# A Fourier layer with group norm: the second transform on four array quadrants, five of sixteen normalisations on ScalarE, loops written out

### Which function is being tuned?

```python
x_ft = jnp.fft.rfft2(x, axes=(-2, -1))
top = jnp.einsum('bixy,ioxy->boxy', x_ft[:, :, :MX, :MY], w1)        # MX = MY = 16
bot = jnp.einsum('bixy,ioxy->boxy', x_ft[:, :, H - MX:, :MY], w2)
out_ft = jnp.zeros((B, C, H, W // 2 + 1), dtype=x_ft.dtype)
out_ft = out_ft.at[:, :, :MX, :MY].set(top)
out_ft = out_ft.at[:, :, H - MX:, :MY].set(bot)
x_spec = jnp.fft.irfft2(out_ft, s=(H, W), axes=(-2, -1))
x_loc = jnp.einsum('oi,bixy->boxy', conv_w, x) + conv_b[None, :, None, None]
h = jax.nn.gelu(x_spec + x_loc + x, approximate=False)
g = h.reshape(B, GROUPS, C // GROUPS, H, W)
mu = g.mean(axis=(2, 3, 4), keepdims=True)
var = g.var(axis=(2, 3, 4), keepdims=True)
h = ((g - mu) / jnp.sqrt(var + EPS)).reshape(B, C, H, W)
return h * gn_w[None, :, None, None] + gn_b[None, :, None, None]
```

### Which lines change?

The second transform goes to four quadrants of the array where it went to two (the part of the frequencies now chooses the output partitions, and both parts of a set share a bank). In the inverse stage ScalarE normalises tiles 4, 7, 10, 13 and 15 of each image, each in two halves ahead of a gelu, with a bias that VectorE negates once per image; VectorE keeps the other eleven. SyncE's stores wait on the engine that normalised the tile. The hardware loops of the inverse stage are written out on all five engines.

```diff
@@ -69,6 +69,8 @@
 LEAD = 2
+ACT_NORMS = (4, 7, 10, 13, 15)
+DVE_NORMS = tuple(t for t in range(TILES) if t not in ACT_NORMS)
 RING = NX + TILES
@@ -199,7 +201,7 @@
         mean_var, dev, spread = small[:, 0:2], small[:, 2:3], small[:, 3:4]
-        var_eps, rstd, scale, shift = (small[:, i:i + 1] for i in range(4, 8))
+        var_eps, rstd, scale, shift, minus_shift = (small[:, i:i + 1] for i in range(4, 9))
@@ -248,6 +250,8 @@
         normed = sem("normed")
+        flipped = sem("flipped")
+        act_normed = sem("act_normed")
         sp_turn = sem("sp_turn")
@@ -263,6 +267,10 @@
             return b, (TILES * j + t) % RING, RING // PHASES * i + (TILES * j + t) // RING
+        def before(image):
+            return (image[0], image[1] - 1) if isinstance(image, tuple) else image - 1
@@ -380,7 +388,10 @@
                 b, r, _ = at_ring(b, t)
-                sp.wait_ge(normed, TILES * b + t + 1)
+                if t in ACT_NORMS:
+                    sp.wait_ge(act_normed, len(ACT_NORMS) * b + ACT_NORMS.index(t) + 1)
+                else:
+                    sp.wait_ge(normed, len(DVE_NORMS) * b + DVE_NORMS.index(t) + 1)
                 sp.sem_inc(sp_turn, 1)
@@ -415,7 +426,7 @@
             stores_and_loads(0, True)
-            with sp.Fori(0, 2) as i:
+            for i in range(2):
                 for j in range(1, PHASES + 1):
@@ -449,11 +460,12 @@
                 pe.sem_inc(a_begun, 1)
-                for part, (k0, k1) in enumerate(((0, K_LOW), (K_LOW, KH))):
-                    for wb in range(WB):
+                for wb in range(WB):
+                    for part, (k0, k1) in enumerate(((0, K_LOW), (K_LOW, KH))):
+                        to = slice(part * 64, (part + 1) * 64)
                         for g in range(SETS):
                             half = slice(g * 64, (g + 1) * 64)
-                            mm = pe.matmul(ps_main[half, 2 * g + part, 0:(k1 - k0) * SET], dft_w[half, wb, :],
+                            mm = pe.matmul(ps_main[to, g, 0:(k1 - k0) * SET], dft_w[half, wb, :],
                                            sums[half, k0:k1, wb, :], start=(wb == 0), stop=(wb == WB - 1))
@@ -563,7 +575,7 @@
             image(0, True, False)
-            with pe.Fori(0, 2) as i:
+            for i in range(2):
                 for j in range(1, PHASES + 1):
@@ -626,7 +638,17 @@
-            def image(image, last):
+            def norm(image, t, half):
+                b, r, _ = at_ring(image, t)
+                if half == 0:
+                    act.wait_ge(flipped, b + 1)
+                part = ring[r][:, half * GRP:(half + 1) * GRP]
+                done = nc.scalar.activation(part, part, ACT.Identity, bias=minus_shift, scale=scale)
+                if half == 1:
+                    done.then_inc(act_normed, 1)
+            def image(image, first, last):
                 b = at_ring(image, 0)[0]
@@ -634,6 +656,8 @@
                     for g in (2 * t, 2 * t + 1):
+                        if not first and t + LEAD in ACT_NORMS:
+                            norm(before(image), t + LEAD, g % 2)
                         act.wait_ge(pre, GROUPS_B * b + g + 1)
@@ -646,12 +670,15 @@
                 high_parts(0, 0, jj)
-            image(0, False)
-            with act.Fori(0, 2) as i:
+            image(0, True, False)
+            for i in range(2):
                 for j in range(1, PHASES + 1):
-                    image((i, j), False)
+                    image((i, j), False, False)
             for j in range(1, PHASES + 1):
-                image((2, j), j == PHASES)
+                image((2, j), False, j == PHASES)
+            for t in ACT_NORMS:
+                for half in range(2):
+                    norm((2, PHASES), t, half)
@@ -676,7 +703,7 @@
                     for part, (k0, k1) in enumerate(((0, K_LOW), (K_LOW, KH))):
-                        src = ps_main[half, 2 * g + part, 0:(k1 - k0) * SET].rearrange("p (k c) -> p k c", c=SET)
+                        src = ps_main[part * 64:(part + 1) * 64, g, 0:(k1 - k0) * SET].rearrange("p (k c) -> p k c", c=SET)
                         nc.vector.transpose(cols[half, k0:k1, :], src).then_inc(a_cols, 1)
@@ -715,20 +742,18 @@
-            def before(image):
-                return (image[0], image[1] - 1) if isinstance(image, tuple) else image - 1
             def image(image, first, last):
...
                         norm(before(image), t)
+                    nc.vector.tensor_scalar(minus_shift, shift, -1.0, None, ALU.mult).then_inc(flipped, 1)
                 for t in range(TILES):
...
                         low_parts(b + nxt // SL, nxt % SL, t % SL_TILES)
-                    if not first and t + LEAD < TILES:
+                    if not first and t + LEAD in DVE_NORMS:
                         norm(before(image), t + LEAD)
@@ -736,6 +761,8 @@
                             nc.vector.bn_stats(stats[:, 2 * g + k, :], ring[r][:, o:o + BANK]).then_inc(bn, 1)
+                if not first:
+                    dve.wait_ge(act_normed, len(ACT_NORMS) * b)
                 dve.wait_ge(bn, 4 * TILES * (b + 1))
@@ -760,12 +787,13 @@
             image(0, True, False)
-            with dve.Fori(0, 2) as i:
+            for i in range(2):
                 for j in range(1, PHASES + 1):
...
                 image((2, j), False, j == PHASES)
-            for t in range(TILES):
+            nc.vector.tensor_scalar(minus_shift, shift, -1.0, None, ALU.mult).then_inc(flipped, 1)
+            for t in DVE_NORMS:
                 norm((2, PHASES), t)
@@ -818,7 +846,7 @@
                 copies(0, 0, jj)
-            with pool.Fori(0, B - 1) as b:
+            for b in range(B - 1):
                 image(b, False)
```

### Where does the old version spend its time?

One profiled execution on the slowest core, in us unless ns is written; L12 is line 12 of the kernel. 1 busy time (PEld: TensorE's weight loads), 2 busy tenths in 40 slices (PEclk: granted clock), 3 DMA queues, 4 the chain that ended last, 5 costly groups with the idle time before them and its releaser, 6 DMA issues.

```text
span 2390.4 us, 33974 instructions
## 1 busy us (share of the span) xinstructions
PE 1982.8 (83%) x11844; PEld 1103.6 (46%) x11844; DVE 1694.1 (71%) x2276; ACT 1035.8 (43%) x1285; POOL 669.8 (28%) x306
## 2 busy tenths in 40 slices
PE   6867877777886769988988999899899888999991
PEld 2433333333333635555555555455555545555550
DVE  2433333332433547999989889999999999899995
ACT  0211112111211546655655565565566555565650
POOL 0000000000000023545444445445454444444440
PEclk9999998998998869999998999899999999999996
DMA  9999989999898990999999989899999999999898
GB/s 386 368 347 351 387 326 352 389 362 345 342 387 320 243 338 10 352 350 370 363 330 369 369 365 375 328 380 388 360 391 385 364 351 356 348 406 379 345 402 341
DMA packets 161266, 837.84 MB, mean 350 GB/s; under 512 B 15696, under 2 KB 24784, under 8 KB 94544
## 3 DMA queue, kind: packets, MB, share of 16 engines
q1 hardware_dynamic: 160144, 823.08, 89.8%
q10 hardware_dynamic: 960, 12.58, 2.3%
HBM read 562.97 MB, written 272.63 MB: 350 GB/s over the span
## 4 chain that ended last, share of the span: by engine, by line
DMA 40%; PE 26%; DVE 19%; issue 7%; SPq 4%; ACT 2%; POOL 1%; DVEq 0%; ACTq 0%; POOLq 0%
DMA out<-head 18%; DMA head<-in_x 16%; DVE stats L738 8%; PE ps_main L539 7%; PE ps_extra L442 6%; PE ps_slice L442 5%; PE ps_main L456 5%; DMA out<-tail 5%; DVE row_modes L712 5%; DVE head L716 4%; PE ps_main L543 2%; ACT row_modes L627 1%; DMA head<-in_L_conv_w_im 1%; PE ps_slice L510 1%; DVE tail L716 1%
## 5 line engine op out<-in xcount | busy, mean ns | idle before, releaser
L539 PE MATMUL ps_main<-head,mix 128*128 128x512 f32 x1664 | 891.5, 618 | 76.1 <-DMA head<-in_x 50.2
L543 PE MATMUL ps_main<-idft_w,row_modes 128*128 128x256 f32 x2048 | 844.2, 494 | 0.0
L543 PEld LDWEIGHTS ps_main<-idft_w,row_modes 128*128 128x128 f32 x2048 | 399.2, 195 | 518.2 <-issue 518.2
L639 ACT ACTIVATE head<-ps_main,params 128x1024 f32<-128x1024 f32 x416 | 459.4, 1113 | 404.8 <-PE ps_main L543 402.5
L797 POOL CAST row_modes<-row_modes 32x2048 fp32r<-32x2048 f32 x128 | 268.5, 2098 | 1114.9 <-ACT row_modes L627 1095.6
L738 DVE BATCH_NORM_STATS2 stats<-head 128x6 f32<-128x512 f32 x832 | 512.9, 678 | 36.2 <-ACT head L639 35.9
L801 POOL CAST row_modes<-row_modes 32x2048 fp32r<-32x2048 f32 x128 | 344.7, 2693 | 353.5 <-DVE row_modes L712 349.1
L712 DVE TENSOR_TENSOR row_modes<-ps_slice,row_modes 32x512 fp32r<-32x512 f32 x512 | 352.8, 689 | 25.7 <-ACT row_modes L627 9.3
L627 ACT CAST row_modes<-ps_slice 32x512 fp32r<-32x512 f32 x512 | 309.9, 605 | 98.8 <-PE ps_slice L510 89.4
L669 DVE STREAM_TRANSPOSE head<-ps_slice 128x512 f32<-128x512 f32 x128 | 124.3, 1046 | 317.2 <-PE ps_main L456 178.0
L589 ACT COPY spec<-cols 32x512 f32 (+1 forms) x64 | 69.6, 1087 | 635.5 <-DVE cols L680 634.4
(11 more groups left out here) (46 smaller groups left out, 820.6 us busy)
## 6 DMA issues: line engine op xcount, KB each, us to landing
head<-in_x SPq DMA_DIRECT2D x464, 1024.0 KB, 8.9
out<-head SPq DMA_DIRECT2D x208, 1024.0 KB, 9.5
tail<-in_x SPq DMA_DIRECT2D x48, 1024.0 KB, 8.1
out<-tail SPq DMA_DIRECT2D x48, 1024.0 KB, 9.3
head<-in_L_conv_w_im ACTq DMA_DIRECT2D x8, 1024.0 KB, 16.6
modes<-mixed_modes SPq DMA_DIRECT2D x128, 64.0 KB, 3.7
head<-in_L_conv_w_re ACTq DMA_DIRECT2D x4, 1024.0 KB, 11.1
head<-in_L_conv_w_re SPq DMA_DIRECT2D x4, 1024.0 KB, 20.7
```

The costliest lines, as they stand in the source:

```text
L539: pe.matmul(bank, mix[:], ring[r][:, o:o + BANK], start=True, stop=True, skip_group_check=True)
L543: mm = pe.matmul(bank[:, a * W:(a + 1) * W], rows[sl % 2][:, row, :], idft_w[:], start=False, stop=True, skip_group_check=True)
L639: nc.scalar.activation(ring[r][:, o:o + GRP], ps_main[:, 2 * (g % 2):2 * (g % 2) + 2, :].rearrange("p a n -> p (a n)"), ACT.Gelu, bias=par ...
```

### What were the times without the change?

| | |
|---|---|
| time, median of three runs | 2403.52 us (2369.53 to 2408.87) |
| profiled execution, its own time | 2392.26 us |
| span of the profile | 2390.4 us |
| mean granted TensorE clock | 0.935 |
| PE / DVE / ACT / POOL busy | 1982.8 / 1694.1 / 1035.8 / 669.8 us |
| data moved, mean rate | 837.84 MB, 350 GB/s |
| transfers' share of the chain of waits | 40% |

### What was predicted before the run?

It took transfers and TensorE to matter in the forward stage, and transfers, VectorE and TensorE to stand close together in the inverse stage. Sum: 2403 - 20 - 28 - 5 = 2350 us, range 2305 to 2398.

### What happened to the run time?

New time over old: 0.9689, so faster.

| | before | after |
|---|---|---|
| time, median | 2397.97 us (2369.53 to 2408.87, 4 runs) | 2312.38 us (2306.72 to 2325.49, 4 runs) |
| ratio, 95% interval | | 0.9689 (0.9587 to 0.9791): faster |
| span of the profile | 2390.4 us | 2308.0 us |
| mean granted TensorE clock | 0.935 | 0.946 |
| data moved, mean rate | 837.84 MB, 350 GB/s | 837.65 MB, 363 GB/s |

The account below looks back on a forecast made before the run.

Parts of the forecast that it names:

- The burst gets 3.7 us shorter per image: Second transform in the forward stage: its 64 matmuls on four quadrants save 3.7 us per image, 59 us over sixteen.
- The forward stage gives 20 us: Forward stage: the burst can starve the load queue, so shortening it was taken to save 20 us.
- a ceiling of 49 us of idle transfers: Forward stage: transfers idle for only about 6% of 820 us, 49 us, which limits the saving.
- The inverse stage gives 28 us: Inverse stage: five normalisations leave VectorE, 7.6 us per image; transfers can return about 55 us, of which 28 us was taken.
- Writing out the loops gives nothing.: Inverse stage loops: removing a few gaps of about 3 us was set against more code to fetch, 0 us.
- After the last image 5 us.: End of the kernel: eleven tiles remain on VectorE, 7.6 us less, while stores still drain, saving 5 us.
- ScalarE's halves delay gelu and TensorE loses 4 us per image: Inverse stage, tiles 5 and 8: late gelu costs TensorE about 4 us per image, time about 2440 us; slower given 0.07.
- the 1.1 us estimated from gelu: Inverse stage: each of ScalarE's ten normalisation halves takes an estimated 1.1 us like its gelu pieces, 11 us per image.

### Why was the prediction right in its range and wrong in its parts?

The main cause of the measured gain, and its largest single part, is the forward stage. The second transform is a burst of 64 small matmuls per image between two tiles of the first transform. On two quadrants of the array 61 of them took 7.3 us, on four 62 took 3.8 us. While the burst ran TensorE freed no slot, and SyncE held the loads behind it: its queue waited 585 us for TensorE in the forward stage before and 535 us after. With the short burst the transfers' share of the first 360 us rose from 0.94 to 1.00 and their rate from 361 to 381 GB/s, and the stage ended 53.5 us earlier (736.5 against 790.0 us), of 82.4 us between the two spans. The traces without the new placement end the stage at 781 to 790 us, every trace with it at 736 to 740. In launches the new placement and order alone gave less: 2354.5 against 2390.3 us, ratio 0.988, which is 28 us by the ratio and 36 by the medians, of 75 and 86 for the whole change. The new order of the matmuls alone left the burst at 7.3 us and gave nothing, ratio 1.005. The whole change without the new placement was not run.

The rest comes from the inverse stage, out of ScalarE's share and the written-out loops together. The fourteen images that can be compared had a median of 93.0 us before, 91.6 with the loops alone written out, 91.2 with ScalarE's share alone and 90.2 and 90.3 in two traces of the whole change. Images of over 95 us, three to five of fourteen wherever the computing engines kept their loops, were none or one wherever these were written out. So the written-out loops take away most of the long images, and beside them ScalarE's share shortens the usual image by some 1.4 us (with the new placement, ScalarE's share and the loops kept, the median was 92.7 us). Each of these figures is from one execution, and why a loop brings long images is open. TensorE's granted clock over the fifteen images rose with the change, from 0.96 to 0.97, and its busy time per image fell from 83.8 to 82.1 us; whether that is a part of the cause or follows from it was not tried.

The Trainium skill, "TensorEngine Tiling (Array Packing)", section "Key Properties", says that different tiles of the array can load weights and multiply in parallel. The trace agrees: 0.12 us per matmul on two tiles, 0.06 us on four.

Point by point:

- *The burst gets 3.7 us shorter per image*, scaled from the first transform, which already used four quadrants. Near: 7.28 us for 61 matmuls became 3.84 us for 62, 3.4 us less.
- *The forward stage gives 20 us*, of a ceiling of 49 us of idle transfers. This is the mis-sized term: it gave 53.5 us. The prediction computed the ceiling and then took less than half of it without a row that said why. All sixteen bursts, 3.4 us each, are 55 us, and nearly all of it came off the stage. The ceiling was too low as well: up to the last burst the transfers were busy for 0.94 of 790 us at 355 GB/s before and for 0.99 of 736.5 us at 380 GB/s after, so some 40 us of the gain are idle time gone, and some 13 us are transfers that took less time for the same bytes.
- *The inverse stage gives 28 us, because VectorE loses 7.6 us per image and the transfers' idle 4% shrinks.* The sum was near, 33.4 us in the first trace and 41.4 in a second, but the mechanism was not the one named, so that nearness is luck. VectorE's busy time per image fell by 5.2 us, from 86.8 to 81.6. The transfers' idle share did not shrink, 0.96 busy before and after; their rate rose from 365 to 374 GB/s. With ScalarE's five tiles alone the kernel took 2381.8 us, ratio 0.998, not to be told from nothing. Beside the written-out loops and the quadrants this part was worth 20 us by the medians of the full change with and without it (2308 and 2328 us; their intervals against before overlap, and so do their executions).
- *Writing out the loops gives nothing.* Wrong. Alone it gave 14 us by the ratio (0.994, interval 0.991 to 0.997) and 20 us by the medians, and keeping the loops in the otherwise full change cost 33 us by the medians (2341 against 2308 us). The prediction looked at the few gaps of about 3 us where a loop turns, and not at what SyncE does at every transfer inside the loop: the store followed its load by 0.59 us instead of 0.45 us, and the queue's own time between waits was 312 instead of 276 us of 1240. But these 36 us are not the whole account. With the loops kept everywhere but on SyncE its own time fell to 268 us, and the kernel took 2327.7 us, ratio 0.971 (0.966 to 0.976): TensorE still waited 39 us for tiles, and four of fourteen images still took over 95 us. SyncE's loop is likely a part, and the long images point at the loops of the computing engines for the rest; how the 33 us divide is open.
- *After the last image 5 us.* Wrong, it gave nothing: from the last image's statistics to the end every trace took 48.2 to 48.7 us, with sixteen normalisations on VectorE, with eleven, and with eleven of half size. The stores drain in that time: VectorE's last sixteen normalisations of before ended 23 us before the span did.
- *ScalarE's halves delay gelu and TensorE loses 4 us per image*, the way to the slower side. The mechanism appeared: TensorE's waits for gelu between 1000 and 2280 us grew from 14.4 to 61.4 us, 3.4 us for each of 14 images. They became TensorE's longest waits, but the waits for arriving tiles shrank by more, from 65.9 to 11.4 us, and all its waits together went from 125 to 119 us. ScalarE's half took 1.23 us, not the 1.1 us estimated from gelu.

So the range (2305 to 2398 us) held 2312 us, near its low end, and the predicted 2350 us was 38 us too high. The traces account for 29 us of that: 33.5 us too little for the forward stage and 5.4 for the images, against 5 us at the end that did not come and 4.2 us by which the stretch between the stages grew. The other 9 us are the difference between the two profiled executions, 82 us apart, and the medians 2403 and 2312, 91 us apart.

What holds the inverse stage after the change: with VectorE's normalisations cut to half their length, 77 us busy per image in place of 82, the kernel took 2317 us, no less than the full change. TensorE's waits for arriving tiles rose to 35 us from 3, and so did its waits on nothing but issue, to 35 from 2. So VectorE no longer sets the pace. What stands closest to full are the transfers, busy for 0.95 to 0.96 of the time at 374 to 376 GB/s, and TensorE with 82 of 90 us; which of them does was not tried.

The Trainium skill, "Runtime: NRT & Kernel Launch", section "Instruction fetch mechanics", says that a taken branch outside the fetched pages forces a fetch before work goes on. The traces agree as far as they go: where TensorE's loop goes round it stood 0.6 to 3.7 us on nothing but issue in each of the six kernels that keep it, 3.2 us in before, and not there with the loops written out. That is once in the stage and does not explain the 33 us. All of TensorE's waits on issue between 1000 and 2280 us sum to 9 us before and 10.5 us with the whole change.

### What carries over to other kernels?

Where transfers are busy for 0.94 of a stage, find what makes the other 0.06: if one recurring burst holds back the release of buffers, as here, what it is shortened by can come off the stage until the transfers are full. Work moved from one engine to another in a stage where several engines and the transfers stand within a few per cent may be worth nothing alone and something in company, so time the parts together and apart. A loop's cost is looked for at every transfer and every image inside it, not at its turns alone. And where a stage repeats, list its repetitions one by one: a mean hides whether the usual one or the long ones changed.

### What did the runs show of the hardware?

- In the full change a 1 MB load was followed by the next store 0.59 us later (median) in SyncE's loop and 0.45 us later written out, with an issue of 0.35 and 0.34 us itself. With the loops kept on the other engines alone it was 0.45 us too.
- The small instruction on 128x1 values with which VectorE works out the shift took 0.22 us in every kernel with VectorE's loop kept and 1.72 us, as a mean of 16, in every kernel with it written out (24 us more in all). Why was not looked into.
- In the full change with the loops kept, six images of 89.3 to 91.0 us came with a granted clock of 0.96 to 0.98 of 2.4 GHz, and the four of 97.8 to 102.1 us with 0.93, TensorE busy 86 to 90 us in place of 82 to 83, and transfers at 338 to 362 GB/s, against 346 to 393. Which of the three came first was not tried.
- Relieving an engine did not steady the stage. In two traces of the full change fourteen images took 87.7 to 94.6 us and 89.3 to 91.6 us each; with half of VectorE's normalising work left out the same fourteen took 86.3 to 97.2 us.
